# Graph network layer: a second tile of every eighth chunk fetched row by row, and source rows turned first

**Profiler page.** One profiled execution on the slowest core, in us unless ns is written; L12 is line 12 of the kernel. 1 busy time (PEld: TensorE's weight loads), 2 busy tenths in 40 slices (PEclk: granted clock), 3 DMA queues, 4 the chain that ended last, 5 costly groups with the idle time before them and its releaser, 6 DMA issues.

```text
span 4136.2 us, 88821 instructions
## 1 busy us (share of the span) xinstructions
PE 2900.5 (70%) x15386; PEld 2619.8 (63%) x15387; DVE 2418.9 (58%) x5325; ACT 646.9 (16%) x1629; POOL 3026.5 (73%) x3205
## 2 busy tenths in 40 slices
PE   3766666666666666666778777777777777778774
PEld 3766666666666666666766666666666666666664
DVE  6765555655555555555665555555555555555556
ACT  1111111101101111100231111111111112112112
POOL 6777777777777777777357777777777777777774
PEclk7555555555555555555576777777767777666665
DMA  5211211111111121121033333333333223333321
GB/s 145 47 43 42 45 42 43 45 42 43 44 43 42 42 45 42 42 44 43 19 76 66 70 69 68 66 68 73 66 67 74 66 66 71 70 67 68 72 64 25
DMA packets 383896, 235.25 MB, mean 57 GB/s; under 512 B 299623, under 2 KB 306068, under 8 KB 382837
## 3 DMA queue, kind: packets, MB, share of 16 engines
q0 software_dynamic: 100864, 104.99, 12.7%
q10 hardware_dynamic: 250822, 108.40, 10.9%
q1 hardware_dynamic: 31406, 15.06, 1.5%
HBM read 222.87 MB, written 5.30 MB: 55 GB/s over the span
## 4 chain that ended last, share of the span: by engine, by line
POOL 65%; issue 22%; PE 7%; DVE 3%; DMA 2%; ACT 1%; DVEq 0%; ACTq 0%; SPq 0%
POOL zring L517 65%; DMA zring<-xtab,srcT 2%; PE ps L875 2%; PE ps L895 2%; PE ps L904 1%; PE ps L850 1%; ACT arena L682 1%; DVE arena L1455 0%; PE ps L920 0%; DMA wl<-in_L_gnn_W_att_b_dram 0%; DVE small L1340 0%; DVE ts L1271 0%; DVE ubb L1273 0%; DVE pd L1284 0%; DVE small L1325 0%
## 5 line engine op out<-in xcount | busy, mean ns | idle before, releaser
L517 POOL DMA_INDIRECT zring<-htab,srcT x1576 | 1495.0, 949 | 501.3 <-issue 480.6
L517 POOL DMA_INDIRECT zring<-xtab,srcT x1512 | 1433.3, 948 | 461.2 <-issue 442.6
L895 PE MATMUL ps<-ident,arena 128*128 128x128 f32 x1616 | 419.1, 441 | 454.4 <-ACT arena L682 454.4
L875 PE MATMUL ps<-arena,big 128*128 128x32 f32 x3232 | 554.7, 336 | 228.8 <-issue 121.2
L875 PEld LDWEIGHTS ps<-arena,big 128*128 128x128 f32 x3232 | 534.9, 259 | 264.3 <-issue 263.5
L895 PEld LDWEIGHTS ps<-ident,arena 128*128 128x128 f32 x1616 | 359.8, 328 | 481.2 <-ACT arena L682 429.4
L1208 DVE SCALAR_TENSOR_TENSOR acc<-acc,fac,ps 65x32 f32 (+1 forms) x808 | 165.4, 243 | 650.1 <-issue 597.4
L1160 DVE TENSOR_TENSOR_SCAN ps<-neg,arena,ps 128x512 f32<-128x512 bf16 x402 | 517.8, 1288 | 46.9 <-issue 22.8
L875 PE MATMUL ps<-arena,zring 128*65 128x32 f32 x3232 | 395.5, 297 | 211.4 <-issue 126.0
L875 PEld LDWEIGHTS ps<-arena,zring 128*65 128x65 f32 x3232 | 370.6, 229 | 226.9 <-issue 226.9
L1162 DVE TENSOR_TENSOR_SCAN arena<-neg,ps 128x512 f32<-128x512 bf16 x404 | 493.0, 1220 | 13.9
(11 more groups left out here) (183 smaller groups left out, 2606.7 us busy)
## 6 DMA issues: line engine op xcount, KB each, us to landing
neg<-negd ACTq DMA_DIRECT2D x404, 128.0 KB
landed<-xtab SPq DMA_DIRECT2D x3072, 0.3 KB
landed<-htab SPq DMA_DIRECT2D x3072, 0.2 KB
big<-in_edge_attr_dram ACTq DMA_DIRECT2D x101, 256.0 KB
arena<-in_edge_attr_dram ACTq DMA_DIRECT2D x100, 256.0 KB
zring<-htab,srcT POOLq DMA_INDIRECT x1576
landed_act<-xtab ACTq DMA_DIRECT2D x1536, 0.3 KB
landed_act<-htab ACTq DMA_DIRECT2D x1536, 0.2 KB
```

The lines of the kernel that those rows point to most:

```text
L517: g.indirect_dma_start(zz[k % NZ][0:rows_, s, 0:w], None, tab[:, :], bass.IndirectOffsetOnAxis(ap=srcT[0:rows_, k * SPC + s:k * SPC + s + ...
L875: last = pe.matmul(bank(5 + s % 2, 0, NW)[0:rows_, :], lhs[b][:, s, 0:rows_], oh[s2][:, s, 0:NW], start=s < 2, stop=s >= SPC - 2)
L895: last = pe.matmul(bank(s2, i * P, (i + 1) * P), eb[:, i * P:(i + 1) * P], ident[:, :], start=True, stop=True)
```

**Starting point.**

- time, median of 3 runs: 4132.12 us (4129.28 to 4132.30)
- the profiled execution: 4138.13 us, span of its trace 4136.2 us
- busy: POOL 73%, PE 70%, DVE 58%, ACT 16% of the span
- chain that ended last: POOL gathers (L517) 65%, issue 22%, PE 7%, DVE 3%, DMA 2%
- gathers of the first layer from the table `xtab`: 1512 of GpSimd, 3072 single rows by SyncE, 1536 by ScalarE

**Reference program.**

```python
# layer 1 of 2 (indices = [src, dst])
h_trans = features @ W_att_w.T + W_att_b
e_raw = (h_trans @ a1)[src] + (h_trans @ a2)[dst]
e = leaky_relu((e_raw + where(edge_types == 0, 5.0, 0.0)) * scaling, 0.2)
exp_e = exp(e - segment_max(e, dst)[dst])
alpha = exp_e / (segment_sum(exp_e, dst)[dst] + 1e-09)
h_msg = features @ W1_w.T + W1_b
h_neigh = segment_sum(h_msg[src] * alpha[:, None], dst)
x = layernorm(x + leaky_relu(x + h_neigh + (x * h_neigh) @ W2_w.T + W2_b, 0.2))
# layer 2 of 2
h = x @ W_fc.T
eh = edge_attr_64 @ W_fcr.T
alpha = segment_softmax(eh, dst)
agg = segment_sum(alpha * (h[src] + eh), dst)
x = layernorm(x + relu(where(deg > 0, agg + h @ loop_W, h)))
```

**Change tried.** In the first layer the second slot handled row by row comes from every eighth chunk (16, 24, ... 192, 23 of them) and not from every sixteenth (12). Of its 128 rows ScalarE issues 112, 14 in each of the 8 steps before, and SyncE the other 16, after the 128 rows that it fetches already; `EVERY` replaces `SECOND` there. SyncE reads the row numbers 16 at a time in place of 8 and asks for its next list when the last numbers of the one before are in registers, in both layers. In the second layer `SECOND` stays. Ahead of the first layer TensorE turns the source rows, and VectorE copies them to `srcT`, before the products with the attention weights, not after; the clearing of `by_step` moves from VectorE to GpSimd. Two semaphores that nothing used are gone.

```diff
+EVERY = [k for k in range(WIDE, NCH - 2, UNROLL)]
+RPS0 = 14
+MORE = P - UNROLL * RPS0
+LISTS0 = len(EVERY) + 1
...
+        src_act = sb("src_act", [1, UNROLL * RPS0], i32)
+        src_more = sb("src_more", [1, MORE], i32)
...
-            def list_rows(L, i):
+            def list_rows(i):
 
                 first = HALF + AIDED[0] * CH + 3 * P
                 sp.dma_start(src_row[:, :],
                              src[ds(i * (NZ * CH) + first, P)].rearrange("(a e) -> a e", a=1)).then_inc(s_row_list, 16)
 
-            def fetch_rows(L, tab, w, i):
-
-                sp.wait_ge(s_row_list, (L["aided_so_far"] + i) * 16 + 16)
+            def list_more(i):
+
+                first = EVERY[0] * CH + 3 * P + UNROLL * RPS0
+                sp.dma_start(src_more[:, :],
+                             src[ds(i * (UNROLL * CH) + first, MORE)].rearrange("(a e) -> a e", a=1)).then_inc(s_row_list, 16)
+
+            def fetch_rows(L, tab, w, i, lists, last=False):
+
+                sp.wait_ge(s_row_list, lists * 16)
+                apart(sp)
                 for half, done in enumerate(("rows_low", "rows_high")):
-                    if not isinstance(i, int):
+                    if not isinstance(i, int) or i:
                         sp.wait_ge(s_rows_kept, 2 * (L["aided_so_far"] + i) + half - 1)
                     apart(sp)
-                    for lo in range(half * HW, (half + 1) * HW, 8):
+                    for lo in range(half * HW, (half + 1) * HW, MORE):
                         _, at_ = nc.values_load_multi_w_load_instructions(
-                            src_row[0:1, lo:lo + 8], engines=[sp.engine], min_val=0, max_val=N - 1,
+                            src_row[0:1, lo:lo + MORE], engines=[sp.engine], min_val=0, max_val=N - 1,
                             skip_runtime_bounds_check_because="src holds node numbers")
-                        for p in range(8):
+                        if lo == P - MORE and not last:
+                            list_rows(i + 1)
+                        for p in range(MORE):
                             sp.dma_start(landed[lo + p:lo + p + 1, 0:w], tab[ds(at_[p], 1), :]).then_inc(L[done], 16)
 
-            def help_gather(L, tab, w):
-
-                list_rows(L, 0)
-                fetch_rows(L, tab, w, 0)
-                with sp.Fori(1, len(AIDED)) as i:
-                    list_rows(L, i)
-                    fetch_rows(L, tab, w, i)
-
+            def fetch_more(i, last=False):
+
+                if not isinstance(i, int) or i:
+                    sp.wait_ge(s_act_kept, i)
+                apart(sp)
+                _, at_ = nc.values_load_multi_w_load_instructions(
+                    src_more[0:1, 0:MORE], engines=[sp.engine], min_val=0, max_val=N - 1,
+                    skip_runtime_bounds_check_because="src holds node numbers")
+                if not last:
+                    list_more(i + 1)
+                for p in range(MORE):
+                    row = UNROLL * RPS0 + p
+                    sp.dma_start(landed_act[row:row + 1, 0:XW], xtab[ds(at_[p], 1), :]).then_inc(s_more_rows, 16)
+
+            def help_both(i, last=False):
+
+                fetch_rows(layers[0], xtab, XW, i, i * 2 + 2)
+                fetch_more(i, last)
+
+            n_more, n_rows = len(EVERY), len(AIDED)
             sp.wait_ge(s_xtd, 32)
-            help_gather(layers[0], xtab, XW)
+            list_rows(0)
+            list_more(0)
+            help_both(0)
+            with sp.Fori(1, n_more - 1) as i:
+                help_both(i)
+            help_both(n_more - 1, last=True)
+            fetch_rows(layers[0], xtab, XW, n_more, 2 * n_more + 1, last=True)
...
-            help_gather(layers[1], htab, D)
+            list_rows(0)
+            fetch_rows(layers[1], htab, D, 0, n_more + n_rows + 1)
+            with sp.Fori(1, n_rows - 1) as i:
+                fetch_rows(layers[1], htab, D, i, i + n_more + n_rows + 1)
+            fetch_rows(layers[1], htab, D, n_rows - 1, n_more + 2 * n_rows, last=True)
...
+            g.memset(by_step[:, :], 0).then_inc(s_const, 1)
...
-                        if k in SECOND and s == SPC - 2:
+                        if k in L["second"] and s == SPC - 2:
                             continue
                         rows_ = min(E - (HALF + k * CH + s // 2 * P), P) if s % 2 else P
                         g.indirect_dma_start(zz[k % NZ][0:rows_, s, 0:w], None, tab[:, :],
                                              bass.IndirectOffsetOnAxis(ap=srcT[0:rows_, k * SPC + s:k * SPC + s + 1], axis=0)
-                                             ).then_inc(L[f"z_loaded_{k % NZ}"], 32 if k in SECOND and s == 0 else 16)
+                                             ).then_inc(L[f"z_loaded_{k % NZ}"], 32 if k in L["second"] and s == 0 else 16)
...
+            def list_act0(k):
+
+                act.dma_start(src_act[:, :], src[ds(k * CH + 3 * P, UNROLL * RPS0)].rearrange("(a e) -> a e", a=1)).then_inc(s_act_list, 16)
+
+            def keep_act0(m, u):
+
+                L = layers[0]
+                k = m * UNROLL + u
+                if u == 0 and (not isinstance(m, int) or k in EVERY):
+                    act.wait_ge(L["act_rows"], (m - 1) * (UNROLL * RPS0 * 16))
+                    act.wait_ge(s_more_rows, (m - 1) * (MORE * 16))
+                    act.wait_ge(L["sum_done"], k - NZ + 1)
+                    act.activation(z0[0][:, SPC - 2, :], landed_act[:, :], ACT.Copy).then_inc(s_act_kept, 1)
+
+            def fetch_act0(m, u):
+
+                k = (m + 1) * UNROLL
+                if isinstance(m, int) and k not in EVERY:
+                    return
+                if u == 0:
+                    act.wait_ge(s_act_list, m * 16)
+                    if late(m, m - 1):
+                        act.wait_ge(s_act_kept, m - 1)
+                apart(act)
+                _, at_ = nc.values_load_multi_w_load_instructions(
+                    src_act[0:1, u * RPS0:(u + 1) * RPS0], engines=[act.engine], min_val=0, max_val=N - 1,
+                    skip_runtime_bounds_check_because="src holds node numbers")
+                for p in range(RPS0):
+                    row = u * RPS0 + p
+                    act.dma_start(landed_act[row:row + 1, :], xtab[ds(at_[p], 1), :]).then_inc(layers[0]["act_rows"], 16)
+                if u == UNROLL - 1 and (not isinstance(m, int) or k + UNROLL in EVERY):
+                    list_act0(k + UNROLL)
...
-                keep_act(L, m, u, b, z0, XW, L["sum_done"])
-                fetch_act(L, m, u, b, xtab, XW)
+                keep_act0(m, u)
+                fetch_act0(m, u)
 
             act.wait_ge(s_tab, 1)
             act.wait_ge(s_xtd, 32)
-            list_act(SECOND[0], 0)
-            run_steps(act, 6, step0, ahead=WIDE, body=WIDE)
+            list_act0(EVERY[0])
+            run_steps(act, 6, step0, ahead=UNROLL)
...
+            rows_transposed(1)
             pe.wait_ge(s_watt, 16 * 4)
             pe.matmul(bank(7, 0, D + 1), wa[:, 0:1].to_broadcast([D, P]), wAtt, start=True, stop=True)
             pe.matmul(bank(7, D + 1, 2 * D + 2), wa[:, 1:2].to_broadcast([D, P]), wAtt, start=True, stop=True).then_inc(s_vsp, 1)
-            rows_transposed(1)
...
+            dve.wait_ge(s_rowT, 1)
+            for h in range(2):
+                last = dve.tensor_copy(halves(srcT)[h], ps[:, h * HT:(h + 1) * HT])
+            chain(last)
+            dve.sem_inc(s_srcT, 1)
+
             dve.wait_ge(s_vsp, 1)
...
-            chain(dve.memset(by_step[:, :], 0))
+            dve.wait_ge(s_const, NCONST + 1)
...
-                    dve.wait_ge(s_act_kept, 2 * L["second_so_far"] + n8 - 1)
+                    copies = n8 - 1
+                    if isinstance(m, int) and L is layers[0]:
+                        copies = min(copies, len(EVERY))
+                    dve.wait_ge(s_act_kept, L["kept_so_far"] + copies)
```

More of the change, by code:

```diff
@@ L175, in gnn_kernel @@
         join = sb("join", [P, 8])
+        assert len(AIDED) == len(EVERY) + 1
         landed = sb("landed", [P, XW])
@@ L178, in gnn_kernel @@
         landed_act = sb("landed_act", [P, XW])
-        src_act = sb("src_act", [1, HW], i32)
+        src_act = sb("src_act", [1, UNROLL * RPS0], i32)
+        src_more = sb("src_more", [1, MORE], i32)
         zring = sb("zring", [P, NZ * SPC * XW])
@@ L317, in gnn_kernel @@
             layers[L]["aided_so_far"] = L * len(AIDED)
-            layers[L]["second_so_far"] = L * len(SECOND)
+            layers[L]["kept_so_far"] = L * len(EVERY)
+            layers[L]["second"] = SECOND if L else EVERY
         s_rows_kept = sem("rows_kept")
@@ L322, in gnn_kernel @@
         s_act_list = sem("act_row_list")
+        s_more_rows = sem("more_rows")
         s_sdst_edge = sem("sdst_of_edges")
@@ L330, in gnn_kernel @@
         s_score_part = sem("score_parts_done")
-        s_edge_loaded = [sem(f"edge_loaded_{i}") for i in range(4)]
+        s_edge_loaded = [sem(f"edge_loaded_{i}") for i in range(2)]
```

(15 more changed lines are left out.)

**Effect.** New time over old: 0.9958, so close to no change.

The changed kernel takes 4113.77 us (median of 6 runs, 4111.91 to 4115.72) where the kernel before took 4132.11 us: 18.3 us less, a ratio of 0.9958 with a 95% interval of 0.9948 to 0.9969 (12.8 to 21.5 us). It is faster, and the forecast of 20.7 us lies inside that interval.

The account below looks back on a forecast made before the run. GpSimd's gathers were taken to set the pace. 13.8 us from 11 fewer gathers and 6.9 us from the earlier start make 20.7 us off 4132.1, so about 4111.5 us, range 4106 to 4134.

Parts of the forecast that it names:

- GpSimd as the limit: First layer's loop: GpSimd sets the pace, its waits for TensorE none longer than 0.3 us; a pass takes 62 gathers, 77.7 us.
- The rows: Row-by-row slots in the first layer go from 12 to 23, taking 11 gathers of 1.253 us off GpSimd: 13.8 us.
- The start: Ahead of the first layer: source transposes turned first end some 6.9 us earlier, the first gather with them, and that is kept.
- SyncE: SyncE's issuing per pass of 8 chunks: 144 rows at 0.518 us come to 74.6 us, which just fits.
- the strongest way to the other side: SyncE's row grows to 0.57 us, a pass takes 82 us, kernel about 4210 us; held less likely, slower overall 0.16.
- ScalarE: ScalarE's 9.7 us step: 14 rows take 5.4 us, arithmetic about 1 us, flags 1.1 us every second step; it fits.

**Why the prediction was nearly right.**

**What paid.** The change gains 18.3 us (4132.11 to 4113.77), in two parts. Main cause: GpSimd issues 11 indirect gathers less in the first layer (1512 to 1501 from the table), at 948 ns each and 305 ns before each. With this part, and SyncE's new way of reading its lists, but without the new start, the kernel took 4120.15 us against 4132.87, 12.7 us less. Second cause: GpSimd begins earlier, since the source rows are turned before the attention products, not after. With this part alone it took 4127.33 us, 5.5 us less. What SyncE's new reading gives by itself in the second layer was not tried; the traces leave room for 1 to 4 us.

**GpSimd as the limit: right.** It was predicted from waits of 0.3 us at most that GpSimd alone sets the pace. After the change its gathers in the first layer's loop still wait for nothing (four waits for TensorE, 1.2 us in all), and its pass is 62 gathers in 77.6 us against a forecast of 77.7. TensorE's clock has no part in it: from 200 to 1900 us the granted clock was 0.50 before and after, the lower level (1.2 GHz), with TensorE busy for 1119 and 1112 us of the 1700. Of 18 executions of the kernel before, nine had a mean granted clock near 0.85 over the span and nine near 0.6, and their medians are 4132.97 and 4132.37 us. What moved is issuing time, not transfer time: the DMA engines' mean share in that stretch is 0.19 before and 0.22 after, and 0.23 in the kernel with the new start alone, which moves the same rows as before. The Trainium skill ("DMA: Bandwidth & Descriptors", section "Issuing engines are not separate DMA queues") says that DMAs issued by ScalarE, SyncE or GpSimd end on the same 16 DMA engines and that issuing them from several engines saves only time on the sequencers. The trace agrees for the rows: from GpSimd's first gather from the table to its last it took 1893.25 us before and 1879.37 after, 13.9 us less, which is 11 times GpSimd's 1.253 us.

**The rows: right.** Forecast were 13.8 us, 11 gathers at 1.253; measured 12.7 (interval 7.4 to 16.5). In the traces the stretch from the layer's first gather to its last went from 1977.7 to 1962.1 us with the whole change and to 1962.7 without the new start, 15.6 and 15.0 us less. No run shows this term to be too large or too small.

**The start: right in kind, mis-sized.** Forecast were 6.9 us, and no loss at the first reuse of a buffer. The second half held: with the start alone the first and the last gather of the layer both came 6.1 us earlier. The size was 6.1 us in the traces and 5.5 in the medians (interval 2.1 to 9.5). The 6.9 us rested on a cast of the sources that ends at 7.6 us; in the trace after it begins at 7.28 us and ends at 8.3, as the list landed 0.75 us later, and the transposes begin 0.2 us behind it. Once they follow the cast directly, a list that lands later moves the first gather. The difference between 20.7 and 18.3 us is smaller than the interval (12.8 to 21.5); 0.8 us of it are the start's, and the rest is not resolved.

**SyncE: the sum was nearly right, by two errors that cancel.** Forecast for a pass of SyncE were 74.6 us for 144 rows, from 0.518 us a row; measured 76.5 us, of which 1.1 are waits. The rows cost less than forecast (112 in 54.3 us, 0.485 each), but some 4.4 us go by between the last row of a pass and the first of the next, as seen where SyncE never waited. The danger named as the strongest way to the other side, a SyncE whose pass grows to 82 us and a kernel of 4210 us, is real and close: with 16 more rows a pass SyncE needs 84.0 us, and the kernel takes 4213.66 us, 100 us more. The stated reason for it, rows that slow each other down, did not come, so that the two times lie so near is luck.

**ScalarE: this step failed, without harm.** It was said to use 5.4 us of issuing, about 1 us of arithmetic and in half the steps 1.1 us for flags of a step of 9.7 us. It uses 8.9 to 9.2 us and 76.5 us of a pass of 77.6, so its room was 1.1 us a pass and not over 2 us a step. Left out was the reading of the 14 row numbers, up to 2.8 us a step, and 3 us at the turn of its loop, which the change makes come every 8 steps and not every 16. That an engine works back to back did not mean that it was one row from the limit either: with 16 rows per step and none at SyncE the kernel took 4114.83 us in its one run, the same, as 16 numbers were read in 0.8 us.

**What to carry to other kernels.**

Where an engine that issues gathers sets the pace, each gather moved to another queue is worth its issue time, as long as the other queue's whole pass (rows, reading of addresses, turn of the loop) stays shorter than the pass of the first. Take that pass from one round to the next, less the engine's waits, not from the time per row: here SyncE's 75.4 us fitted into GpSimd's 77.6, and 84.0 cost 100 us. A start that moves the limiting engine's first instruction is kept when that engine never waits behind it: here the last gather of the layer came earlier by the same 6.1 us as the first.

**What the runs showed of the hardware.**

Reading 14 row numbers into ScalarE's registers ahead of the rows took 2.8 us in the steps without flags, 16 numbers 0.8 us, 12 numbers 0.6 us (205.00 to 205.58 us) and 8 numbers, before, 0.3 us (1008.82 to 1009.15). In the other steps, behind the flags, 14 numbers took 1.9 us (1012.47 to 1014.40), 16 took 1.7 (1006.88 to 1008.54), 12 took 1.4 and 8 took 1.2. So with 8, 12 and 16 numbers a step with flags takes about 0.85 us more, with 14 about 0.95 us less. The steps with 2.8 us are those whose numbers start at an odd multiple of 56 bytes in the list, the only starts in these kernels that are no multiple of 16 bytes. Less the 0.85 us, the same 14 numbers at the other starts took an estimated 1.0 us, so the count alone does not make the 2.8; that the start does is likely, but no run moves it alone.

At the turn of ScalarE's loop 3.0 us pass between its last DMA (done at 1029.57 us) and the next activation (1032.53), whose rows had been issued by 990 us; with 16 rows per step it is the same 3.0 us. The kernel before shows that it is the turn: its loop has 16 steps, and between the same two instructions 2.7 to 3.1 us pass at the turn (955.26 to 958.08 us) and 0.4 us in the middle of the loop's body (1032.75 to 1033.19). The Trainium skill ("Runtime: NRT & Kernel Launch", section "Instruction fetch mechanics") says that a taken branch whose target is not among the fetched instructions makes the engine wait for a fetch. The traces agree in that the gap comes once per turn and not in other steps; that a fetch is what fills it no run here shows.

In single executions the second layer's gathers ran from first to last in 1974.7 and 1973.6 us with SyncE's old code and in 1971.7, 1971.7, 1970.8 and 1972.8 us with the new one, which asks for its list earlier. This is 1 to 4 us, close to what single executions vary by, and is left open.
